# Early-fusion transformer block on 8 cores: per-head context products on half of TensorE's columns, and another token order in the second group

**Trace summary.** One profiled execution on the slowest core, in us unless ns is written; L12 is line 12 of the kernel. 1 busy time (PEld: TensorE's weight loads), 2 busy tenths in 40 slices (PEclk: granted clock), 3 DMA queues, 4 the chain that ended last, 5 costly groups with the idle time before them and its releaser, 6 DMA issues.

```text
span 95.2 us, 1700 instructions; the slowest of 8 cores (92.8 to 95.2 us)
## 1 busy us (share of the span) xinstructions
PE 87.5 (92%) x639; PEld 73.9 (78%) x639; DVE 52.1 (55%) x129; ACT 36.6 (38%) x95; POOL 25.1 (26%) x68
## 2 busy tenths in 40 slices
PE   4999799759999999989999999998999999999970
PEld 4989578548678847458999999997999979878540
DVE  4497364852598726999678253773544746000040
ACT  2300003683258096043346933629546033732000
POOL 6996333089600058900300030013000040000000
PEclk9999999999999999999999999999999999999999
DMA  1999999933665677200000000000000000200002
GB/s 32 287 193 275 281 248 228 211 103 88 161 162 121 137 170 176 54 0 0 0 0 0 3 7 0 0 0 0 7 0 0 0 0 7 83 0 0 0 5 93
DMA packets 3736, 7.46 MB, mean 78 GB/s; under 512 B 992, under 2 KB 1680, under 8 KB 3728
## 3 DMA queue, kind: packets, MB, share of 16 engines
q1 hardware_dynamic: 3312, 7.12, 30.2%
q10 hardware_dynamic: 416, 0.23, 0.9%
HBM read 4.02 MB, written 0.43 MB: 47 GB/s over the span
## 4 chain that ended last, share of the span: by engine, by line
PE 63%; DMA 11%; DVE 9%; ACT 6%; SPq 5%; issue 2%; POOL 1%; DVEq 0%; ACTq 0%
PE banks L1018 12%; DMA raw<-w_all 11%; PE banks L1003 8%; PE banks L932 7%; PE banks L946 6%; PE banks L875 4%; PE banks L876 3%; PE banks L877 3%; PE banks L859 3%; PE banks L967 3%; DVE nb L650 3%; SPq L294 2%; PE banks L904 2%; PE banks L825 2%; ACT v L453 2%
## 5 line engine op out<-in xcount | busy, mean ns | idle before, releaser
L631 DVE TENSOR_REDUCE bounds<-banks 91x8 f32<-91x512 f32 (+1 forms) x18 | 11.5, 680 | 3.8 <-PE banks L877 3.8
L685 DVE TENSOR_TENSOR h<-banks,h 128x384 f32<-128x384 f32 (+2 forms) x7 | 3.0, 440 | 13.2 <-PE banks L1018 10.8
L932 PE MATMUL banks<-v,kp 91*128 91x68 f32 (+1 forms) x72 | 9.4, 266 | 0.0
L932 PEld LDWEIGHTS banks<-v,kp 91*128 91x128 f32 (+1 forms) x72 | 9.2, 192 | 0.1
L1003 PE MATMUL banks<-qk_hi,up_hi 128*128 128x256 f32 (+1 forms) x36 | 8.9, 320 | 0.0
L330 POOL TENSOR_TENSOR var_eps<-bn_mv,ln_eps 128x1 f32<-128x1 f32 (+2 forms) x6 | 1.4, 234 | 26.6 <-DVE bn_mv L582 26.6
L798 PE MATMUL banks<-qk_lo 128*128 128x256 f32 x40 | 7.2, 345 | 1.3 <-DVE qk_lo L707 1.3
L1018 PE MATMUL banks<-w_sb,front 128*128 128x192 f32 (+1 forms) x36 | 8.0, 350 | 0.0
L469 ACT ACTIVATE qp<-banks 128x272 f32<-128x272 f32 x12 | 4.5, 396 | 8.1 <-PE banks L918 8.1
L798 PEld LDWEIGHTS banks<-qk_lo 128*128 128x128 f32 x40 | 6.6, 245 | 1.3 <-DVE qk_lo L707 1.3
L875 PE MATMUL banks<-proj_hi,qk_hi 128*91 128x512 f32 (+1 forms) x18 | 7.3, 404 | 0.1
(11 more groups left out here) (115 smaller groups left out, 189.6 us busy)
## 6 DMA issues: line engine op xcount, KB each, us to landing
stack<-qk_hi SPq DMA_DIRECT2D x16, 102.0 KB, 2.2
front<-front_x SPq DMA_DIRECT2D x3, 320.0 KB, 6.0
stack<-qk_lo SPq DMA_DIRECT2D x8, 102.0 KB, 2.3
w_sb<-w SPq DMA_DIRECT2D x1, 576.0 KB, 9.3
second<-x_second SPq DMA_DIRECT2D x1, 384.0 KB, 10.4
raw<-w_all SPq DMA_DIRECT2D x1, 384.0 KB, 11.5
raw<-w_all SPq DMA_DIRECT2D x2, 192.0 KB, 9.6
raw<-w_t SPq DMA_DIRECT2D x1, 384.0 KB, 7.6
```

The costliest lines, as they stand in the source:

```text
L631: nc.vector.tensor_reduce(bounds[g][0:rows, t].rearrange("p (s h) -> p s h", s=2)[:, :, heads], banks[0:rows, dash_bank(g, n)].rearrange(" ...
L932: last = nc.tensor.matmul(banks[:, FOUR[g][2 + n], o:o + images * 2 * VW], kp[g][0:rows, t, p * P:(p + 1) * P], v_aug[g][t][0:rows, :, 2 * ...
```

**Starting point.**

| what | before |
| --- | --- |
| time, median of 3 runs | 96.83 us (96.73 to 97.54) |
| the profiled execution's time | 96.95 us |
| its span on the slowest core | 95.2 us |
| TensorE busy (x639) | 87.5 us, 92% |
| TensorE weight loads busy (x639) | 73.9 us, 78% |
| VectorE busy | 52.1 us, 55% |
| ScalarE busy | 36.6 us, 38% |
| GpSimd busy | 25.1 us, 26% |
| context matmuls, L932 (x72) | 9.4 us, mean 266 ns |
| down-projection matmuls, L1018, both groups (x60) | 13.4 us |
| granted TensorE clock, all 40 slices | 0.9 or more |

**Task.**

```python
h = tokens(x) @ W + b;  h = concatenate([h, txt], axis=1)      # 64 x 68 x 192
qp = softmax_kernel(q, proj, is_query=True)                    # per head: 68 x 64
kp = softmax_kernel(k, proj, is_query=False)
k_sum = jnp.sum(kp, axis=2)
d_inv = 1.0 / jnp.einsum('bhsm,bhm->bhs', qp, k_sum)
ctx = jnp.einsum('bhsm,bhsd->bhmd', kp, v)                     # per image and head: 64 x 16
out = jnp.einsum('bhsm,bhmd,bhs->bhsd', qp, ctx, d_inv)
h = h + out.reshape(B, S, DIM) @ Wo
h = h + gelu(layernorm(h) @ in_weight.T + in_bias) @ out_weight   # hidden 768
```

**Patch.** Context: a matmul takes one head. Its 64 weight columns go to the left half of the array's columns for an even head and to the right half for an odd one, and its 34 moving columns are that head's values for two images. There are 12 matmuls a key tile where there were 6. A group's context lies in one bank, a group's copies are two of 64x408 elements in place of four of 64x204, and the interleaving with the queries has three blocks a group in place of six.

Feed-forward: the second group's tokens are stored with the 48 left rows first, and the down-projection of that tile takes the first 128 token columns as weights, so that it writes 128 rows, of which 48 are read.

```diff
-            left = 2 * P + g * QUAD
+            (_, main), (_, text) = token_tiles(g)[0:2]
...
-            tiles = [(P, slice(0, P)), (P, slice(P, 2 * P))]
-            return tiles + [(LEFT_ROWS, slice(2 * P, 2 * P + LEFT_ROWS))] if g == 1 else tiles
+            first = g * LEFT_ROWS
+            tiles = [(P, slice(first + n * P, first + (n + 1) * P)) for n in range(2)]
+            return tiles + [(LEFT_ROWS, slice(0, LEFT_ROWS))] if g == 1 else tiles
...
-            def copy_context(g, n):
-                act.wait_ge(ctx_mm[g], n + 1)
+            def copy_context(g):
+                act.wait_ge(ctx_mm[g], 1)
                 for r in range(2):
                     rows, cols = slice(r * FEAT, (r + 1) * FEAT), slice(r * VW, (r + 1) * VW)
                     nc.scalar.activation(
-                        context[g][rows, :, 3 * n:3 * n + 3, cols],
-                        by_pairs(banks[rows, FOUR[g][2 + n], 0:G * PAIRS * VW])[:, :, :, cols],
+                        context[g][rows, :, :, cols],
+                        banks[rows, FOUR[g][2], 0:G * PAIRS * VW].rearrange("p (q b c) -> p b q c", b=G, q=PAIRS),
                         ACT.Copy).then_inc(ctx_ready[g], 1)
...
-                for p in range(3 * n, 3 * n + 3):
-                    o = (p % 3 * G + first) * 2 * VW
-                    last = nc.tensor.matmul(banks[:, FOUR[g][2 + n], o:o + images * 2 * VW],
-                                            kp[g][0:rows, t, p * P:(p + 1) * P],
-                                            v_aug[g][t][0:rows, :, 2 * p:2 * p + 2].rearrange("p b h c -> p b (h c)"),
-                                            start=(t == 0 and p % 3 == 0), stop=(t == LAST_KEYS and p % 3 == 2),
-                                            skip_group_check=True)
+                for p in range(PAIRS):
+                    o = (p * G + first) * VW
+                    for r in range(2):
+                        head = 2 * p + r
+                        last = nc.tensor.matmul(
+                            banks[r * FEAT:(r + 1) * FEAT, FOUR[g][2], o:o + images * VW],
+                            kp[g][0:rows, t, head * FEAT:(head + 1) * FEAT], v_aug[g][t][0:rows, :, head],
+                            start=(t == 0 and p == 0), stop=(t == LAST_KEYS and p == PAIRS - 1), skip_group_check=True)
...
                 else:
-                    left_rows, left = token_tiles(g)[2]
-                    tiles = ((left_rows, left, FOUR[0][3], 0), (rows, main, FOUR[1][2], 0), (rows, text, FOUR[1][3], 0))
+                    tiles = ((P, slice(0, P), FOUR[0][3], 0), (rows, main, FOUR[1][2], 0), (rows, text, FOUR[1][3], 0))
...
-            context_of(0, 0, 0)
+            context_of(0, 0)
             queries(0, 0)
             queries(0, 1)
-            context_of(0, 1, 0)
             transpose_bounds(1)
             queries(0, 2)
-            context_of(0, 0, 1)
             queries(0, 3)
-            context_of(0, 1, 1)
+            context_of(0, 1)
             queries(0, 4)
             queries(0, 5)
-            context_of(0, 0, 2)
-
-
             features_k(1, 0)
-            context_of(0, 1, 2)
+            context_of(0, 2)
             features_k(1, 1)
...
             queries(1, 0)
-            context_of(1, 0, 0)
             queries(1, 1)
+            context_of(1, 0)
             transpose_o(0)
-            context_of(1, 0, 1)
             queries(1, 2)
-            context_of(1, 1, 0)
             queries(1, 3)
+            context_of(1, 1)
             project_o(0)
-            context_of(1, 1, 1)
             queries(1, 4)
-            context_of(1, 0, 2)
             queries(1, 5)
-            context_of(1, 1, 2)
+            context_of(1, 2)
```

More of the change, by code:

```diff
@@ L239, in by_tiles @@
             images = view.rearrange("p (b s) -> p b s", s=SEQ)
-            left = 2 * P + g * QUAD
-            return ((images[:, :, 0:MAIN], g, slice(0, P)), (images[:, :, PATCHES:SEQ], g, slice(P, 2 * P)),
-                    (images[:, :, MAIN:PATCHES], 1, slice(left, left + G * LEFT)))
+            (_, main), (_, text) = token_tiles(g)[0:2]
+            return ((images[:, :, 0:MAIN], g, main), (images[:, :, PATCHES:SEQ], g, text),
+                    (images[:, :, MAIN:PATCHES], 1, slice(g * QUAD, g * QUAD + G * LEFT)))
         def in_images(view):
@@ L262, in passes @@
             return split_passes(w0_hi[:, c0:c1], w0_lo[:, c0:c1], w1_hi[:, c0:c1], w1_lo[:, c0:c1], *x)
-        def by_pairs(bank):
-            return bank.rearrange("p (q b c) -> p b q c", b=G, q=PAIRS // 2)
         CLEARED = sum(len(images) for images in KEY_IMAGES) + 1
@@ L345, in _ @@
             nc.gpsimd.memset(ln_eps[:], LN_EPS).then_inc(const_pool, 1)
-            gap = slice(2 * P + G * LEFT, 2 * P + QUAD)
+            gap = slice(G * LEFT, QUAD)
             nc.gpsimd.memset(ot[1][:, :, gap].bitcast(F32), 0.0).then_inc(const_pool, 1)
@@ L535, in _ @@
             act.wait_ge(const_pool, 5 + 2 * CLEARED)
-            copy_context(0, 0)
             exp_k(1, 0)
-            copy_context(0, 1)
+            copy_context(0)
             exp_k(1, 1)
@@ L546, in _ @@
             exp_q(1, 4)
-            copy_context(1, 0)
             exp_q(1, 5)
-            copy_context(1, 1)
+            copy_context(1)
             act.wait_ge(b1_in, 16)
@@ L919, in features_q, with context_of @@
                                  ).then_inc(fq_mm[g], 1)
-            def context_of(g, n, t):
+            def context_of(g, t):
                 if t < LAST_KEYS:
@@ L941, in attend @@
                 pe.wait_ge(qp_ready[g], PAIRS)
-                pe.wait_ge(ctx_ready[g], 4)
+                pe.wait_ge(ctx_ready[g], 2)
                 for b in (2 * n, 2 * n + 1):
```

**Effect.** Change in run time: -3.5%.

The change makes the kernel 3.4 us faster: 93.52 us median (93.43 to 94.08) against 96.93 us (96.73 to 97.54) for the kernel before on the same chip, a ratio of 0.965 with a 95% interval of 0.959 to 0.971. The profiled execution took 93.47 us with a span of 91.5 us, against 96.95 and 95.2.

A forecast was written before the change was run, and what follows sets the result against it. TensorE was taken to bound both changed places. Down-projection -1.8, context +0.2, copies +0.2 and bunched queries +0.2 summed to -1.2 us: 95.6 us forecast, between 93.8 and 98.3.

The forecast's parts named there:

- Down-projection, forecast -1.8 us: Second group's down-projection: the wider tile takes away both changes of width, 0.30 us a chunk, 1.8 us over six.
- Context, forecast +0.2 us: Context blocks: 144 records at some 40 ns take 5.8 us against 7.4, saving 1.6; twelve width changes cost 1.8.
- The price of entering and leaving the narrow width, forecast 0.15 us a change: Context blocks: each change of width costs half of the down-projection's 0.30 us a chunk; twelve changes cost 1.8 us.
- Copies and bunched queries, forecast +0.4 us: Longer copies ahead of the attend product, +0.2 us after ScalarE's earlier freedom; bunched queries waiting for their exponentials, +0.2 us.
- The strongest way to the other side, no overlap of the halves at 98.6 us: Context: halves do not overlap, so records take 8.8 us plus 1.8 for width changes, 3.2 us more than before.

**Why the prediction was wrong.**

The direction was right and the size was not: 1.2 us were forecast, 3.4 measured, and 93.52 us lies under the range of 93.8 to 98.3. The main cause of the gain is the end of the changes of width in the second group's down-projection, 1.96 us of TensorE's path; the second is that two heads' matmuls run side by side on the two halves of the columns, which nets 1.2 us over the two context stretches, where the forecast had a loss.

- *Down-projection, forecast -1.8 us:* right. A chunk of six records took 1.30 us and takes 0.97, and the stretch fell from 9.65 to 7.69 us. The reason given, idle weight loads where the width changes, is shown: with the 48-column tile kept but its twelve records put in one run, two changes in place of twelve, the kernel took 93.96 us, and the run cost 0.33 us more than the wide tile instead of 1.96.
- *Context, forecast +0.2 us:* this step failed, in one factor. The forecast set 40 ns for a 64-column record, between 61 ns for halves that wait for each other and 31 for halves that work fully side by side. They work nearly fully side by side: two records on different halves take 56 ns together, 28 each, where on one half they take 49 each, so 144 records take 4.0 us instead of 5.8. With twelve changes of width at the price below this is 5.6 to 5.9 us against 7.4 before, so the term was -1.5 to -1.8 and not +0.2. Ordering the same records so that neighbours share a half made them 49 ns and the kernel 96.24 us, 2.7 us slower; keeping 128 weight columns, two heads a matmul, in the new order of blocks gave 95.07 us. So the side-by-side work is the cause, and neither the smaller loads alone nor the longer blocks.
- *The price of entering and leaving the narrow width, forecast 0.15 us a change:* right in size. A block of 24 records takes up about 0.92 us, from 57.18, where TensorE's next record was due, to the next one's start at 58.10, and 0.67 of it are records, so 0.13 a change; cutting the context blocks in two cost 0.31 us for each added block on a core at full clock, so 0.16 a change, where cutting blocks of 128 columns cost nothing. The Trainium skill, "TensorEngine Tiling (Array Packing)", section Key Properties, says that changing the tiling mode, though not the tile, drains TensorE, and that different tiles can load and multiply in parallel. The traces agree with both: gaps of 0.23 and 0.29 us at changes of width, none inside a block whose records alternate between the halves, and 28 against 49 ns.
- *Copies and bunched queries, forecast +0.4 us:* about right, +0.6. The features behind the first transposed bounds wait 0.22 us more, and TensorE's idle time in the second context stretch grew from 0.41 to 0.81 us, through the output projection that it now reaches too early (0.29 us) and the longer copies (0.27 us more between the last context record and the attend product). Only part of it comes from the order of blocks: with the 128-column matmuls in the new order the two stretches grew by 0.26 us, and the wait at the output projection was not there. The rest shows only with the shorter blocks, which bring TensorE to the output projection sooner. So the context's -1.8 becomes the -1.2 us that the two stretches lost.
- *The strongest way to the other side, no overlap of the halves at 98.6 us:* it fell; even with the overlap taken away by the order of heads the kernel took 96.24 us.

The sum by the traces is -1.96 - 1.2 = -3.2 us, and from the first context record to TensorE's last all eight cores show 3.25 us less. What differs ahead of that and behind it, 0.3 and 0.2 us on the slowest cores of the two profiled executions, is within what sets the cores of one execution apart.

**What to carry to other kernels.**

Look for idle weight loads where fp32 matmuls of 48 or 64 weight columns meet wide ones: here each such pair of changes cost 0.25 to 0.33 us. Padding the 48-column tile to 128 columns, so that it writes rows that nobody reads, was free, as with its 192 moving columns a record took 0.163 us at either width. Where narrow tiles pay, as in products of small heads, let neighbours alternate between the halves and keep them in long blocks. When a price is unknown and its two bounds are worked out, carry both through to the end as cases with their own chances, rather than forecast a value between them, which here neither case would have given.

**What the runs showed of the hardware.**

The side-by-side work holds even for very short matmuls: 64 weight and 34 moving columns, two records take 56 ns together when they lie on different halves, and 49 ns each when the heads are ordered so that neighbours lie on one half. On one half they were also faster than the attend product's records of 68 weight and the same 34 moving columns, 61 ns.

Not every narrow matmul changes the width. Before, the fp32r output projection goes from 128 to 48 weight columns and back with no gap:

```profile
73.87 0.35 PEld L967 LDWEIGHTS banks<-w_hi,ot 128*128 128x128 f32 x3
74.19 0.21 PEld L967 LDWEIGHTS banks<-w_lo,ot 128*48 128x48 f32 x2
74.37 0.21 PEld L967 LDWEIGHTS banks<-w_hi,ot 128*48 128x48 f32 x2
74.54 0.62 PEld L1018 LDWEIGHTS banks<-w_sb,qp 128*128 128x128 f32 x4
```

The gaps stood only beside the fp32 matmuls of 48 and 64 columns, and the transposes with 64 columns (L887) stand on the chain with 0.24 us for three in both kernels. Why these differ was not tried, and whether matmuls of other narrow widths leave gaps was not either.
